# Layer 0 of a graph network: edges scattered into sorted blocks, not into source-ranked rows

**Profiler page.** One profiled execution on the slowest core, in us unless ns is written; L12 is line 12 of the kernel. 1 busy time (PEld: TensorE's weight loads), 2 busy tenths in 40 slices (PEclk: granted clock), 3 DMA queues, 4 the chain that ended last, 5 costly groups with the idle time before them and its releaser, 6 DMA issues.

```text
span 4693.6 us, 107364 instructions
## 1 busy us (share of the span) xinstructions
PE 3614.0 (77%) x27568; PEld 2900.4 (62%) x27569; DVE 3208.5 (68%) x8264; ACT 1801.6 (38%) x4389; POOL 2402.4 (51%) x2369
## 2 busy tenths in 40 slices
PE   3589888988976666666668778788778778777876
PEld 1546655656645555555545777775777776777775
DVE  8958777777877777777765665665665665665666
ACT  0015554544521111111113334664333665333665
POOL 2877777777227777777740002772001774000775
PEclk9559888988987778787878999999999999999999
DMA  1111111111023222222331776773776764677676
GB/s 44 37 47 52 48 51 47 47 49 45 8 59 79 75 77 78 76 77 76 79 43 59 214 214 196 203 205 102 214 213 201 203 203 123 191 215 211 194 204 173
DMA packets 675286, 555.19 MB, mean 118 GB/s; under 512 B 160663, under 2 KB 586837, under 8 KB 675230
## 3 DMA queue, kind: packets, MB, share of 16 engines
q0 software_dynamic: 111712, 277.47, 20.8%
q1 hardware_dynamic: 563518, 277.07, 20.6%
HBM read 309.23 MB, written 245.08 MB: 118 GB/s over the span
## 4 chain that ended last, share of the span: by engine, by line
PE 31%; POOL 23%; issue 22%; DVE 19%; DVEq 3%; DMA 1%; ACT 1%; POOLq 0%; ACTq 0%; SPq 0%
PE ps L831 16%; POOL slot_rows L640 12%; PE ps L834 12%; POOL y_sb L651 11%; DVE mid L1631 5%; DVE mid L1647 5%; DVE a_code L1627 2%; DVE iota_h L1627 2%; DVEq L1647 1%; DMA y_sb<-in_x_dram,idx_st 1%; DVE mid L1560 1%; DVEq L402 1%; DVE y_sb L1292 1%; DVE y_sb L1262 0%; PE ps L922 0%
## 5 line engine op out<-in xcount | busy, mean ns | idle before, releaser
L663 POOL DMA_INDIRECT mid<-msgs,block_idx x750 | 724.1, 965 | 1521.9 <-DMA msgs<-mid 1265.1
L831 PE MATMUL ps<-mid 128*128 128x128 f32 (+3 forms) x7668 | 1153.0, 295 | 192.2 <-DVE mid L1647 187.5
L675 ACT ACTIVATE mid<-ps 100x50 f32<-100x50 f32 (+3 forms) x1869 | 760.7, 420 | 1107.2 <-PE ps L834 646.6
L831 PEld LDWEIGHTS ps<-mid 128*128 128x128 f32 (+3 forms) x7668 | 830.7, 175 | 366.3 <-issue 320.3
L651 POOL DMA_INDIRECT y_sb<-in_x_dram,idx_st x808 | 791.9, 980 | 419.3 <-issue 249.6
L640 POOL DMA_INDIRECT slot_rows<-y_sb,row_st x784 | 868.1, 1107 | 264.5 <-issue 237.2
L834 PE MATMUL ps<-y_sb,mid 128*128 x6552 | 786.8, 278 | 229.6 <-DVE mid L1631 222.8
L834 PEld LDWEIGHTS ps<-y_sb,mid 128*128 128x128 f32 x6552 | 748.6, 192 | 269.6 <-issue 269.5
L1647 DVE TENSOR_SCALAR mid<-iota,slot_lo,slot_w 128x128 f32<-128x128 f32 x2250 | 654.4, 365 | 347.2 <-PE ps L831 325.2
L834 PE MATMUL ps<-y_sb 128*128 128x193 f32 x1616 | 441.2, 429 | 267.0 <-DVE mid L1560 186.7
L834 PEld LDWEIGHTS ps<-mid 100*128 100x128 f32 (+2 forms) x1884 | 354.7, 210 | 387.3 <-ACT mid L675 211.3
(11 more groups left out here) (250 smaller groups left out, 3469.4 us busy)
## 6 DMA issues: line engine op xcount, KB each, us to landing
msgs<-mid SPq DMA_DIRECT2D x819, 256.0 KB, 2.6
y_sb<-slot_rows SPq DMA_DIRECT2D x101, 268.0 KB, 3.0
y_sb<-in_edge_attr_dram SPq DMA_DIRECT2D x54, 256.0 KB
y_sb<-in_x_dram,idx_st POOLq DMA_INDIRECT x808, 2.5
slot_rows<-y_sb,row_st POOLq DMA_INDIRECT x784
mid<-msgs,block_idx POOLq DMA_INDIRECT x750, 3.7
y_sb<-in_edge_attr_dram SPq DMA_DIRECT2D x44, 224.0 KB
mid<-codes SPq DMA_DIRECT2D x204, 8.0 KB
```

Source lines behind the costliest of these rows:

```text
L663: nc.gpsimd.indirect_dma_start(out=rows[:, s % RB, :], out_offset=None, in_=msg_blocks, in_offset=bass.IndirectOffsetOnAxis(ap=block_idx[: ...
L675: return nc.scalar.activation(o, i, func, **kw)
L831: return nc.tensor.matmul(o, a, b, start=False, stop=False, skip_group_check=True)
```

**Timings so far.**

- time, median of 3 runs: 4693.09 us
- the profiled execution's own time, and its span: 4695.39 us, 4693.6 us
- TensorE busy: 3614.0 us (77%)
- VectorE busy: 3208.5 us (68%)
- ScalarE busy: 1801.6 us (38%)
- GpSimd busy: 2402.4 us (51%)
- chain that ended last, by engine: PE 31%, POOL 23%, issue 22%, DVE 19%, rest 5%
- mean DMA rate over the span: 118 GB/s

**Computes.**

```python
# N = 3125 nodes, E = 100000 edges, 128 channels, 64 edge attributes, 8 edge types
edge_index = stack([src, dst])
# layer 0: row = src, col = dst
h = x @ W_lin + b_lin
msg = h[dst] + (edge_attr @ W_edge + b_edge)
x = layernorm(x + relu(segment_sum(msg, src, N)))
# layer 1: three relational convolutions (relu between them) on the same edges
def rgcn_conv(x, src, dst, etype, W, root, bias):
    seg = dst * 8 + etype
    sums = segment_sum(x[src], seg, N * 8)
    cnt = segment_sum(ones, seg, N * 8)
    h = (sums / maximum(cnt, 1)).reshape(N, 8, 128)
    return einsum('nrf,rfo->no', h, W) + x @ root + bias
x = layernorm(x + three_convs(x))
```

**Patch.** The ranking by source is removed. Edges are scattered by their sorted position instead: attributes go into DRAM blocks of 4 edges (`units`, 65 floats a row). After the sort a pass over the 250 steps picks x of each slot's destination from SBUF with one-hot products, together with the reciprocal counts that give the slot weights, and stores it beside the attributes of its block (`block_x`). Then 250 gathers fetch whole blocks of 780 floats in the order of their source window, and one-hot products of 195 columns, four accumulated in PSUM, are added to the window sums. The message codes are scattered to DRAM by 250 indirect DMAs of 4 bytes a row; EARLY_CODES = NS puts all of them ahead of the block gathers. The attribute loads go straight to the scattered tile, without the ScalarE copies; the last ones are issued between the stores of x. The blocks' attribute part is cleared beforehand. The relational layers keep their work.

```diff
-    LEAD = 18
-    BUILDS = (EC - LEAD) // 2
+    BLOCK = 3 * BLK * EA1
+    BLOCKS = NS * P + 1
+    XW = D + R
+    LATE = 12
+    EARLY_CODES = NS
+    ZR = 10
+    CLEARS = NS // ZR
...
 # GpSimd
-            in_turns(pool, EC, scatter, NB)
-            in_turns(pool, TC, gather_x, NB)
+            pool.wait_ge(S["attr_cleared"], 16 * (CLEARS + 1))
+            def scatter(i):
+                pool.wait_ge(attr_in[i % NB], 32 * (i // NB) + 32)
+                pool.wait_ge(S["rows_placed"], i // 2 + 1)
+                pool.sem_inc(S["chunk_begun"], 1)
+                for k in range(CH):
+                    nc.gpsimd.indirect_dma_start(
+                        out=units, out_offset=bass.IndirectOffsetOnAxis(ap=row_of[:, i * CH + k:i * CH + k + 1], axis=0),
+                        in_=stage[:, i % NB, k, :], in_offset=None).then_inc(scattered[i % NB], 16)
+            for i in range(EC):
+                scatter(i)
+            def scatter_codes(s0, s1):
+                for s in range(s0, s1):
+                    nc.gpsimd.indirect_dma_start(
+                        out=codes, out_offset=bass.IndirectOffsetOnAxis(ap=code_at[:, s:s + 1], axis=0),
+                        in_=code8[:, s * BLK:(s + 1) * BLK], in_offset=None).then_inc(S["code_scattered"], 16)
+            pool.wait_ge(S["codes_cleared"], 16)
+            pool.wait_ge(S["code_at_made"], 1)
+            scatter_codes(0, EARLY_CODES)
+            for b in range(NB):
+                pool.wait_ge(scattered[b], 16 * CH * -(-(EC - b) // NB))
+            for b in range(4):
+                pool.wait_ge(p_stored[b], p_stored_all(b))
+            for s in range(NS):
+                wait_used(pool, S["q_used"], s - RB + 1)
+                nc.gpsimd.indirect_dma_start(
+                    out=q_rows[:, s % RB, :], out_offset=None, in_=blocks,
+                    in_offset=bass.IndirectOffsetOnAxis(ap=gather_at[:, s:s + 1], axis=0)
+                    ).then_inc(q_gathered[s % RB], 16)
+            scatter_codes(EARLY_CODES, NS)
...
 # SyncE
+            for s in range(NS):
+                if s % 4 == 1 and 4 < s + 7 < NS:
+                    load_dst_codes(s + 7)
+                store_x(s)
+                if s % 8 == 7 and stop + s // 8 < EC:
+                    i = stop + s // 8
+                    load_attr(i, i % NB, i // NB, short)
...
+            load_x()
+            load_weights()
+            sp.wait_ge(S["code_scattered"], 16 * NS)
...
 # ScalarE
-                    for q in range(2):
-                        turn = LEAD + 2 * par + q
-                        build_rows(2 * g + (LEAD + q), q, g + LEAD // 2, turn % NB, pair + turn // NB)
+            def take_x(s, b, n):
+                act.wait_ge(S["p_made"], s + 1)
+                wait_used(act, p_stored[b], 16 * n)
+                copy(p_out[:, b, :].rearrange("p (h k f) -> p k h f", h=2, f=EA1)[:, :, :, 0:HF],
+                     picked_x(b)[:, :, 0:D].rearrange("p k (h f) -> p k h f", h=2)).then_inc(S["p_taken"], 1)
+            in_turns(act, NS, take_x, 4)
...
 # TensorE
-            in_turns(pe, TC, general, NB)
+            def pick_x(s, b, n):
...
+                pe.wait_ge(S["p_picked"], s + 1)
+                wait_used(pe, S["p_looked"], s - 3)
                 for k in range(BLK):
+                    m = whole(picked_x(b)[:, k, :], p_pick[:, b, P * k:P * (k + 1)],
+                              xw_flat[:, ds(w * XW, XW)])
+                m.then_inc(S["p_made"], 1)
+            in_turns(pe, NS, pick_x, 4)
+            pe.wait_ge(S["p_looked"], NS)
+            def sum_blocks(s, b, n):
+                pe.wait_ge(S["q_picked"], s + 1)
+                pe.wait_ge(q_gathered[b], 16 * n + 16)
+                wait_used(pe, S["q_added"], s - 2)
                 for k in range(BLK):
+                    m = nc.tensor.matmul(
+                        ps[:, b % 3, 0:SUM].rearrange("p (a f) -> p a f", a=3), q_sel[:, b % 2, k, :],
+                        q_rows[:, b, :].rearrange("p (a k f) -> p a k f", a=3, k=BLK)[:, :, k, :],
+                        start=k == 0, stop=k == BLK - 1)
+                m.then_inc(S["q_used"], 1)
+            in_turns(pe, NS, sum_blocks, RB)
...
 # VectorE
-            rank(rest_of_rows)
-            tile_windows()
...
                 v.tensor_scalar(pick_s[:, f % 2, :], iota_w[0:Q, 0:NS], s_f[:, f:f + 1], delta[:, f:f + 1],
+                                ALU.is_equal, ALU.mult)
+                v.tensor_scalar(pick_sj[:, f % 2, :], iota[0:Q, :], sj_f[:, f:f + 1], None, ALU.is_equal)
+                v.tensor_scalar(pick_ss[:, f % 2, :], iota_w[0:Q, 0:NS], ss_f[:, f:f + 1], s_delta[:, f:f + 1],
                                 ALU.is_equal, ALU.mult).then_inc(S["cell_picked"], 1)
...
+            prefix_of(4, 0)
+            prefix_of(6, 1)
...
 # in place(g, par), once a group of the sort
+                v.tensor_scalar(pos_3[:, :], pos_f[:, :], 3.0, None, ALU.mult).then_inc(S["pos_step"], 1)
...
+                v.scalar_tensor_tensor(pos_u[:, :], pos_b[:, :], -2.0, pos_3[:, :], ALU.mult, ALU.add
+                                       ).then_inc(S["pos_step"], 1)
...
+                wait_step(7)
+                v.tensor_tensor(row_of[:, ds(g * GC, GC)], pos_u[:, :], behind[:, ds(g * GC, GC)], ALU.max
+                                ).then_inc(S["pos_step"], 1)
+                wait_step(10)
+                dve.sem_inc(S["rows_placed"], 1)
...
-            in_turns_ahead(dve, TC, one_hots, take_chunk, NB)
+            in_turns_led(dve, NS, pick_dst_codes, look_up_weights, 8, 3)
+            def pick_src(s, b, n):
+                dve.wait_ge(q_gathered[b], 16 * n + 16)
+                wait_used(dve, S["q_used"], s - 1)
+                src_of = q_rows[:, b, :].rearrange("p (a k f) -> p a k f", a=3, k=BLK)[:, 1, :, HF:EA1]
+                v.tensor_tensor(q_sel[:, b % 2, :, :], iota1[:, :].unsqueeze(1).to_broadcast([P, BLK, P]),
+                                src_of.to_broadcast([P, BLK, P]), ALU.is_equal).then_inc(S["q_picked"], 1)
+            def add_sums(s, b, n):
...
+                dve.wait_ge(S["q_used"], s + 1)
+                wait_used(dve, S["q_added"], s)
+                v.tensor_tensor(to, to, ps[:, b % 3, 0:SUM], ALU.add).then_inc(S["q_added"], 1)
+            in_turns_led(dve, NS, pick_src, add_sums, RB, 1)
```

More of the change, by code:

```diff
@@ new lines, in gnn_resnorm @@
+        xw = xw_flat.rearrange("p (w f) -> p w f", f=XW)
+        at += NW * XW
+        block_r, gather_at = words(y_sb, at, NS), words(y_sb, at + NS, NS, I32)
+        at += 2 * NS
+        stage = words(y_sb, at, NB * CH * EA1).rearrange("p (b k f) -> p b k f", b=NB, f=EA1)
+        at += NB * CH * EA1
+        assert at <= NW * R * D
+        at = 0
+        looked_w = words(y_sb, at, NS * BLK * R)
+        slot_i, slot_j = words(y_sb, at, HI, I32), words(y_sb, at + HI, HI, I32)
+        at += NS * BLK * R
@@ new lines, in gnn_resnorm @@
+        p_at = at
+        p_pick = words(y_sb, at, 4 * BLK * P).rearrange("p (b m) -> p b m", b=4)
+        at += 4 * BLK * P
+        p_out = words(y_sb, at, 4 * 2 * BLK * EA1).rearrange("p (b f) -> p b f", b=4)
+        at += 4 * 2 * BLK * EA1
+        p_quads = [words(y_sb, at + q * BLK * P, BLK * P, I32) for q in range(2)]
+        at += 2 * BLK * P
+        q_rows = words(y_sb, p_at, RB * BLOCK).rearrange("p (b f) -> p b f", b=RB)
+        at = max(at, p_at + RB * BLOCK)
+        q_sel = words(y_sb, at, 2 * BLK * P).rearrange("p (b k m) -> p b k m", b=2, k=BLK)
@@ L276, in gnn_resnorm @@
         mult = take(COLS)
-        iota_w = take(TILES)
-        diag = take(2 * P, F16).rearrange("p (b a m) -> p b a m", b=2, a=2)
-        pos_f = take(GC)
+        iota_w = take(COLS)
+        pos_f, pos_3, pos_u = (take(GC) for _ in range(3))
         pos_i, pos_a, pos_b, pos_c = (take(GC, I32) for _ in range(4))
@@ L293, in gnn_resnorm @@
         at = sort_at
-        started = take(TILES)[0:NW, :]
-        at = sort_at
         col_hi, col_lo = take(Q), take(Q)
+        part_last = take(1)
         part1, part_hi, part_lo, part_lo0, part_r = (take(1) for _ in range(5))
-        m_win, m_winb, m_rh, m_rhb, m_ew, m_rl, m_sh = (take(Q)[0:Q, :] for _ in range(7))
+        m_win, m_winb, m_rh, m_rhb, m_ew, m_rl, m_sh, m_last = (take(Q)[0:Q, :] for _ in range(8))
         upto = take(P)
@@ L311, in gnn_resnorm @@
         prefix = take(NS)
-        block_i, block_a, block_n = take(NS, I32), take(NS, I32), take(NS, I32)
+        block_i, block_a, block_n = take(NS, I32), take(NS, I32), take(NS)
         sort_end = max(at, picks_end)
@@ L323, in gnn_resnorm @@
         a_pick = take(4 * BLK * P).rearrange("p (b m) -> p b m", b=4)
-        code_st = take(4 * BLK * D)[:, 0:-(-TA // P) * P // 4].bitcast(U8)
-        at -= 4 * BLK * D
         a_out = take(4 * BLK * D).rearrange("p (b f) -> p b f", b=4)
         code_quads = [words(sums, NW * D + q * BLK * P, BLK * P, I32) for q in range(2)]
```

(130 more changed lines are left out.)

615 lines of the change are left out of this document (188 added, 427 removed).

**After the run.** Run time went down by 6.8%.

The changed kernel takes 4372.63 us (median of 4 runs, 4367.62 to 4375.65) against 4692.37 us for the kernel before beside it: ratio 0.9318, 95% interval 0.9302 to 0.9334, or 320 us less. The profiled execution spans 4365.9 us. I had predicted 4555 us with a range of 4450 to 4660 us: the direction was right, the size was missed by 182 us, outside the range.

What follows compares the result with a forecast made beforehand. GpSimd's scatters and codes to 1805 us were the longer path, then 470 us of block gathers to 2280. The first pass so ends 150 us earlier, 138 kept, layers unchanged: 4555 us, range 4450 to 4660.

Steps and rivals of the forecast that it cites:

- a gain of 138 us: Whole kernel: first pass ends 150 us earlier, of which 138 us is kept; layers stay at their old duration.
- Ranking removed, about 92 us saved and 45 us given back, sort from 269 us: Ahead of the sort: ranking goes, 92 us saved; source tables' pick pairs and second prefix cost 45 us; sort starts near 269.
- The sort kept at 1015 us: Sort: VectorE gets 0.7 us more per group, ScalarE loses its staging; length kept at 1015 us, ending near 1285 us.
- A scatter at 1107 ns and 0.24 us of issue, 1.35 us: GpSimd during the sort: each scatter takes 1.35 us; 672 take 905 us and hide behind the sort.
- The last scatters paced by the picking until 1475 us, the codes to 1805 us: After the sort: picking paces 112 scatters until 1475 us, 250 code scatters take 330 us, to 1805; block gathers follow.
- The picking at 1.4 us a step, 350 us: Picking of x after the sort: 250 steps with 136 columns, 1.4 us each, from 1305 to 1655 us.
- The block pass at 1.87 us a step, 470 us: Block gathers after the codes: 1.87 us by 214 GB/s, 1.88 us by columns; 470 us, to 2280 us.
- The way to the other side: Block pass: TensorE at lower clock, four products cost 2.96 us, 740 us instead of 470, about 4825 us; slower: chance 0.09.
- The first pass was to end at 2280 us: End of the block pass, ahead of the layers: codes end at 1805 us, then 470 us of block gathers.

**Why the prediction was wrong in size and right in direction.**

I had predicted a gain of 138 us, and the kernel gained 320.

The main cause of the measured time is GpSimd's queue of indirect DMAs, which sets everything ahead of the layers, and which the change shortens and frees of its stop behind the sort. Before, GpSimd issued 784 scatters from 100 to 1208 us, stood 162 us until the sort was over, and then issued 808 gathers at 1.30 us until 2420 us. After, it issues 784 scatters and 250 code scatters in one run, 1.39 us each, from 273.9 to 1710.5 us, and then only 250 block gathers at 1.51 us, until 2089 us. That it is this queue was shown by moving parts of it. With the 250 code scatters put behind the block gathers, these began 234.6 us earlier; with 150 of them behind, the kernel took 4280.9 us, 92 us less than the change; with the picking of x started 38 us earlier and the queue as it was, it took 4374.8 us, no less.

Along this queue the two traces add up so: the scatters begin 174 us later, since they need the sorted positions; the issues themselves take 342 us less (1815 for 2157 us); the stop of 162 us is gone. That is 330 us, and the first message block is stored 325 us earlier. This sum is read from the traces. The one part of the gain that a run measured by itself is the untying of the sort from the scatters, 88 us: with ScalarE made to wait for the scatters again, and nothing else, GpSimd stood 110 us once more and the kernel took 4460.5 us.

Point by point:

- Ranking removed, about 92 us saved and 45 us given back, sort from 269 us: nearly right. It starts at 243 us. The histogram begins 92 us earlier (18 for 110 us), takes 79 us for 90, at a granted clock of 1.00 where the old one ran at 0.50, and what lies between it and the sort grew from 116 to 146 us, 30 us for the 45 expected.
- The sort kept at 1015 us, with the loss of ScalarE's staging put at nothing: the first step that failed. It took 865 us. The prediction set it against 0.7 us more of VectorE a group and priced neither; it overlooked that in the old sort ScalarE, in order, copied attributes for GpSimd's scatters and waited for a free buffer before the sort's own copies. The old trace showed it: ScalarE stood up to 4.4 us until scatters had landed, 67 us in all between 316 and 1173 us, and the granted clock was 0.87 in the mean. The equality was there to be read too: 16 scatters at the 1.38 us of that stretch are 22 us, and its 857 us hold the instructions of about 39 groups, 22 us each. On the changed kernel, the copies put back without the wait cost 1.5 us, inside the runs' spread; the waits put back without the copies cost 88 us and brought TensorE's pace in the sort to 0.80 at a clock of 0.90.
- A scatter at 1107 ns and 0.24 us of issue, 1.35 us: the idle time was misread. 237.2 us over 784 scatters are 0.30 us, so one takes 1.41 us, as it did after the change (1101.7/783). It made the queue look 47 us shorter than it is, against the other errors.
- The last scatters paced by the picking until 1475 us, the codes to 1805 us: the mechanism (GpSimd is the longer path, the block gathers follow all codes) was right, the size was not. The early sort lets the loads come in time, so GpSimd, which was to stand from about 1180 us until the picking began near 1305 us, never stands, and it is done at 1711 us, 94 us earlier than forecast.
- The picking at 1.4 us a step, 350 us: it took 376 us, with two paces. Beside the attribute scatters a step took 1.17 us (152 stores in 178 us), beside the code scatters 2.1 us (98 in 202 us) with a clock of 0.77. This costs nothing in the changed kernel, since GpSimd's queue ends 132 us later.
- The block pass at 1.87 us a step, 470 us: the second term that was mis-sized. It took 1.51 us a step, 378 us. I had taken the message products' 214 GB/s and 1.24 us as full DMA and full TensorE. They were neither: TensorE was busy 202 of those 260 us and DMA 0.71, so scaling 1.24 us by columns scaled idle time as well. In the block pass DMA moves 271 GB/s and TensorE is busy 292 of 300 us. With two of its four products left out the step fell to 1.39 us at 292 GB/s, so TensorE sets 1.51 us, closely followed.
- The way to the other side, TensorE at its lower clock with 2.96 us for four products: it did not come. TensorE was busy 292 of the 300 us from 1740 to 2040 us, the granted clock stayed at 1.00 and a matrix instruction of 195 columns took 0.18 us, where those of 193 columns that the prediction had read in the old pass took 0.37 us at a clock of 0.50. Of the two levels this is the upper, 2.4 GHz, as the Trainium skill has them ("TensorE: Matmul & The Clock Gate", Part 1); the traces agree, with 0.50 and 1.00 as the values that longer even stretches show.

The first pass was to end at 2280 us and ended at 2098 us, and these 182 us are what the prediction was too high by: 94 us of the queue ahead of the block gathers, and 88 us from there to the end of the block pass. Neither alone would have carried the time out of the range of 4450 to 4660 us: with the wait of ScalarE put back alone the kernel took 4460.5 us, just inside it.

**What to carry to other kernels.**

When an engine in the chain of a stage also serves a slower queue, look for what it waits for there, not for what it works: an in-order wait of a few microseconds on another engine's ring ties the two stages together, and its price is that both run at the slower one's pace (here 22 us a group of the sort for 17.6). When one engine issues all of the indirect DMAs, count its issues and place them, since the queue's order decides: what nobody needs yet goes behind what TensorE waits for, but no further than it can still be hidden (all 250 ahead 4372.6 us, none ahead 4344.5 us, 100 ahead 4280.9 us, the best split not measured). Take a rate as a bound only where the row shows the engine or the DMA full.

**What the runs showed of the hardware.**

Scatters of 128 rows of 4 bytes slow a stream of stores that runs beside them far beyond their own bytes. Alone they keep DMA 0.03 busy. Beside them DMA moved 131 GB/s, almost all of it stores of x, one in 2.1 us, while its share stayed at 0.82; without them the same stores went on at 280 GB/s, one in 1.0 us, with a share of 0.75. Scatters of 260-byte rows at nearly the same rate of issue did not do this: beside them one store of x in 1.17 us and the attribute loads together moved 274 GB/s. The Trainium skill ("DMA: Bandwidth & Descriptors", Specifications) says that below 512 B a transfer is done by read-modify-write; both kinds of scatter are below that, so the rule alone does not explain the difference, which stays open.

Stores of zeros from one SBUF tile to DRAM, 1300 KB each, ran at 335 GB/s over 79 us. They end at about 115 us and nothing waits for them.
